# Two-layer transformer kernel: the spread of keys and queries moved between blocks, and the first attention's tiles, chunk order and masking changed

### What is the reference?

```python
x = x + 0.5 * _L0_ffn_ref(_layernorm(x), ...)
x = x + _L0_attn_ref(_layernorm(x), ...)      # the change acts here
x = x + 0.5 * _L0_ffn_ref(_layernorm(x), ...)
x = x + 0.5 * _L1_ffn_ref(_layernorm(x), ...)
x = x + _L1_attn_ref(_layernorm(x), ...)
x = x + 0.5 * _L1_ffn_ref(_layernorm(x), ...)

def _L0_attn_ref(x, Wq, bq, Wk, bk, Wv, bv, Wo, bo):
    # Q: 16 heads, K and V: 2 heads, 16 features each
    scores = jnp.einsum('bqkgd,bskd->bkgqs', Qg, K) / scale
    scores = jnp.where(causal, -jnp.inf, scores)
    attn = jax.nn.softmax(scores, axis=-1)
    out = jnp.einsum('bkgqs,bskd->bqkgd', attn, V).reshape(Bx, Tx, C)
    return out @ Wo + bo
```

### What was edited?

The second half's spreads are issued by the sync program of `attn0` instead of that of `qkv0`; the staging tile and its semaphores move to the outer scope. The order of pairs is now: group 0 with chunks ascending, then for chunks 3, 2, 1, 0 the other three groups each. Where the last piece of a row of keys is 128 or 256 wide, two heads share a bank and one reduction. In the transposed scores the diagonal is no longer masked by added products; after the exponential, GpSimd fills the masked part of the 128x4x128 block with zeros, and the weighing waits for that. The masks of the maxima tiles stay.

```diff
+def spread_pieces(sp, a, qs, ks, half, done):
+    tokens = slice(half * (T // 2), (half + 1) * (T // 2))
+    for n, (pq, pk) in enumerate(PAIRS0):
+        for r in range(2):
+            to = slice(r * HALF + n * D0, r * HALF + (n + 1) * D0)
+            sp.dma_start(qs[to, :, tokens],
+                         a["q0_scr"].rearrange("m (h two r) e t -> two r (m h) e t", two=2, r=D0)
+                         [r, :, :, pq, tokens]).then_inc(done, 16)
+            sp.dma_start(ks[to, :, tokens], a["k0_scr"].rearrange("(g r) e t -> r g e t", r=D0)
+                         [:, :, pk, tokens]).then_inc(done, 16)
...
-                for b in range(2):
-                    sp.wait_ge(stored[b], 48 * (i + 2))
-                sp.sem_inc(in_dram, 1)
-                tokens = bass.ds(i * (2 * CHUNK), 2 * CHUNK)
-                for n, (pq, pk) in enumerate(PAIRS0):
-                    for r in range(2):
-                        to = slice(r * HALF + n * D0, r * HALF + (n + 1) * D0)
-                        sp.dma_start(qs[to, :, tokens],
-                                     a["q0_scr"].rearrange("m (h two r) e t -> two r (m h) e t", two=2, r=D0)
-                                     [r, :, :, pq, tokens]).then_inc(spread[i], 16)
-                        sp.dma_start(ks[to, :, tokens], a["k0_scr"].rearrange("(g r) e t -> r g e t", r=D0)
-                                     [:, :, pk, tokens]).then_inc(spread[i], 16)
+                if i == 0:
+                    for b in range(2):
+                        sp.wait_ge(stored[b], 48 * 2)
+                    spread_pieces(sp, a, qs, ks, 0, spread[0])
...
+SLOT0 = CHUNK
+def max_pieces(j, qt):
+    length = (qt + 1) * P
+    rest = length % SLOT0
+    heads = min(2, SLOT0 // rest) if rest else 0
+    return [(j, qt, h, 1, k0, SLOT0) for k0 in range(0, length - rest, SLOT0) for h in range(QUAD)] \
+        + [(j, qt, h, heads, length - rest, rest) for h in range(QUAD if heads == 1 else heads)]
 class Attn0Plan:
 
 
 
-    chunks = [(g, c) for g in range(QUADS) for c in (range(CHUNKS) if g + 1 < QUADS else range(CHUNKS)[::-1])]
+    chunks = [(0, c) for c in range(CHUNKS)] + [(g, c) for c in range(CHUNKS)[::-1] for g in range(1, QUADS)]
     units = [(j, kt) for j, (g, c) in enumerate(chunks) for kt in range(CT * c + CT)]
-    tiles = [(j, CT * c + t, kc, h) for j, (g, c) in enumerate(chunks) for t in range(CT) for kc in range(c + 1)
-             for h in range(QUAD)]
+    SLOT, SLOTS = SLOT0, 3
+    tiles = [piece for j, (g, c) in enumerate(chunks) for t in range(CT) for piece in max_pieces(j, CT * c + t)]
...
+            for u, (j, kt) in enumerate(plan.units):
+                if plan.diagonal(u):
+                    off = (kt - CT * plan.chunks[j][1]) * P
+                    pool.wait_ge(exped, 2 + u * 2 + 2)
+                    block_of = prob[:, u % plan.RING, :, off:off + P]
+                    pool.affine_select(out=block_of, in_=block_of, compare_op=ALU.is_ge, fill=0.0, base=0,
+                                       pattern=[[0, QUAD], [1, P]], channel_multiplier=-1).then_inc(cut, 1)
...
+            for b in range(2):
+                sp.wait_ge(stored[b], 48 * 3)
+            spread_pieces(sp, a, qs, ks, 1, spread[1])
             for j, (g, c) in enumerate(plan.chunks):
-                sp.wait_ge(ring_used, BANKS + ring["rows", j] + 1)
+                sp.wait_ge(ring_used, SLOTS + ring["rows", j] + 1)
...
-                dve.tensor_reduce(part[:, qt, h, kc:kc + 1], ring_ps[:, i % BANKS, 0:w], AX.X, ALU.max) \
+                dve.tensor_reduce(part[:, qt, h:h + 2 * heads - 1:2, k0 // SLOT],
+                                  slot_of(i)[:, 0:heads * w].rearrange("p (h w) -> p h w", h=heads), AX.X, ALU.max) \
...
+                for e in range(heads):
+                    h = h0 + 2 * e
+                    rows = slice(h % 2 * HALF, h % 2 * HALF + MAX0)
+                    first = i % SLOTS * SLOT + e * w
+                    ins = pe.matmul(ring_ps[:, first:first + w], qs[rows, 2 * g + h // 2, qt * P:(qt + 1) * P],
+                                    ks[rows, g // 2, k0:k0 + w], start=True, stop=not diagonal)
+                    if diagonal:
+                        ins = masked(ring_ps[:, first + w - P:first + w], h % 2, MASK_QK)
...
-                                    stop=not diagonal)
-                if diagonal:
-                    for h in range(2):
-                        ins = masked(score_ps[:, pair, h, off:off + P], h, MASK_KQ)
+                                    stop=True)
...
+                if plan.diagonal(u):
+                    pe.wait_ge(cut, plan.diagonals_to(u))
```

More of the change, by code:

```diff
@@ L537, in _, with qkv0 @@
                 second_products(half)
-def qkv0(nc, k, a, w_pieces, v_aug, qs, ks, halves, spread):
+def spread_pieces(sp, a, qs, ks, half, done):
[8 more added lines that the diff above has]
+                         [:, :, pk, tokens]).then_inc(done, 16)
+def qkv0(nc, k, a, w_pieces, v_aug, qs, ks, halves, pieces, stored, spread):
     with ExitStack() as stack:
@@ L553, in qkv0 @@
         full = m.sb("full", [P, 3, CHUNK])
-        pieces = m.sb("pieces", [P, 2, 3, 2, CHUNK], F16)
         qk_ps = m.ps("qk_ps", [P, 3, CHUNK])
@@ L564, in qkv0 @@
         padded = m.sem("padded")
-        stored = [m.sem("stored0"), m.sem("stored1")]
-        in_dram = m.sem("in_dram")
         plain = m.sb("plain", [G0, T], F16)
@@ L678, in _ @@
                     ins.then_inc(v_done, 1)
+SLOT0 = CHUNK
[5 more added lines that the diff above has]
+        + [(j, qt, h, heads, length - rest, rest) for h in range(QUAD if heads == 1 else heads)]
 class Attn0Plan:
-    chunks = [(g, c) for g in range(QUADS) for c in (range(CHUNKS) if g + 1 < QUADS else range(CHUNKS)[::-1])]
+    chunks = [(0, c) for c in range(CHUNKS)] + [(g, c) for c in range(CHUNKS)[::-1] for g in range(1, QUADS)]
     units = [(j, kt) for j, (g, c) in enumerate(chunks) for kt in range(CT * c + CT)]
-    tiles = [(j, CT * c + t, kc, h) for j, (g, c) in enumerate(chunks) for t in range(CT) for kc in range(c + 1)
-             for h in range(QUAD)]
+    SLOT, SLOTS = SLOT0, 3
+    tiles = [piece for j, (g, c) in enumerate(chunks) for t in range(CT) for piece in max_pieces(j, CT * c + t)]
+    MOST = -(-T // SLOT)
     LAG = 2
     RING = 4
-    BANKS = 3
     BEHIND = 4
@@ L697, with diagonal, diagonals_to @@
     starts = [u for u, (j, kt) in enumerate(units) if kt == 0]
-    ends = [n + 1 for n, (j, qt, kc, h) in enumerate(tiles) if (qt % CT, kc, h) == (CT - 1, qt // CT, QUAD - 1)]
+    ends = [n + 1 for n, (one, after) in enumerate(zip(tiles, tiles[1:] + [(len(tiles),)])) if after[0] > one[0]]
     STEPS = len(units) + LAG
+    @classmethod
+    def diagonal(cls, u):
+        j, kt = cls.units[u]
+        return kt >= CT * cls.chunks[j][1]
+    @classmethod
+    def diagonals_to(cls, u):
+        return sum(cls.diagonal(v) for v in range(u + 1))
     @classmethod
@@ L743, in ring, with attn0 @@
         return {entry: i for i, entry in enumerate(order)}
-def attn0(nc, k, v_aug, qs, ks, halves, att, spread):
+def attn0(nc, k, a, v_aug, qs, ks, halves, att, stored, spread):
     plan = Attn0Plan
@@ L753, in attn0 @@
     ring = plan.ring()
-    UNITS, BANKS = len(plan.units), plan.BANKS
-    LATE = next(n for n, (j, qt, kc, h) in enumerate(plan.tiles) if qt >= TILES // 2)
+    UNITS, SLOT, SLOTS = len(plan.units), plan.SLOT, plan.SLOTS
+    LATE = next(n for n, (j, qt, h, heads, k0, w) in enumerate(plan.tiles) if qt >= TILES // 2)
     IDENT, MASK_QK, MASK_KQ = range(3)
@@ L758, in attn0 @@
         m = Core(nc, stack, "attn0_")
-        part = m.sb("part", [P, TILES, QUAD, CHUNKS])
+        part = m.sb("part", [P, TILES, QUAD, plan.MOST])
         mx = m.sb("mx", [P, P])
@@ L765, in attn0 @@
         score_ps = m.ps("score_ps", [P, 2, 2, CHUNK])
-        ring_ps = m.ps("ring_ps", [P, BANKS, CHUNK])
+        ring_ps = m.ps("ring_ps", [P, SLOTS * SLOT])
         o_ps = m.ps("o_ps", [P, CHUNK])
@@ L774, in attn0 @@
         exped = m.sem("exped")
+        cut = m.sem("cut")
         weighed = m.sem("weighed")
@@ L778, in attn0, with slot_of @@
         block = stack.enter_context(nc.Block())
+        def slot_of(i):
+            return ring_ps[:, i % SLOTS * SLOT:(i % SLOTS + 1) * SLOT]
         @block.gpsimd
@@ L799, in _ @@
         def _(dve):
-            dve.sem_inc(ring_used, BANKS)
+            dve.sem_inc(ring_used, SLOTS)
             dve.wait_ge(part_blank, 2)
             def reduce_max(n):
-                j, qt, kc, h = plan.tiles[n]
+                j, qt, h, heads, k0, w = plan.tiles[n]
                 c = plan.chunks[j][1]
-                w = min(CHUNK, (qt + 1) * P - kc * CHUNK)
                 i = ring["tile", n]
@@ L820, in reduce_max @@
                         dve.wait_ge(ring_done, ring["rows", j - 1] + 1)
-                    dve.wait_ge(ring_used, BANKS + i + 1)
+                    dve.wait_ge(ring_used, SLOTS + i + 1)
```

(31 more changed lines are left out.)

### What does the profiler show before the change?

The page is one execution under the profiler, slowest core; times in us unless marked ns, Lnnn a source line. Parts: engine busy times, 40 slices in busy tenths (PEclk is TensorE's granted clock), DMA queues, the critical chain, the costliest instruction groups (busy, mean ns, idle before and its releaser), DMA issues. The chain is left out here.

```text
span 2264.4 us, 44662 instructions
## 1 busy us (share of the span) xinstructions
PE 1980.6 (87%) x17088; PEld 1213.7 (54%) x17088; DVE 1665.9 (74%) x3520; ACT 1139.1 (50%) x1674; POOL 983.9 (43%) x854
## 2 busy tenths in 40 slices
PE   4669999998559979995899999999999999979898
PEld 3323333333445544442566666666666666768555
DVE  6569889984775668885887888878788888612665
ACT  1415666687424422331566666666666666710332
POOL 0000000000204415662587888877788888810132
PEclk8758999999759989996999999999999999989899
DMA  1240000000220003455387686657776674262000
GB/s 50 51 66 1 2 1 2 1 1 9 69 94 1 1 19 112 121 157 139 57 113 76 76 113 76 76 76 108 76 76 75 80 76 57 48 232 85 1 19 19
DMA packets 207235, 142.33 MB, mean 63 GB/s; under 512 B 128428, under 2 KB 181052, under 8 KB 202176
## 3 DMA queue, kind: packets, MB, share of 16 engines
q1 hardware_dynamic: 202768, 137.58, 35.6%
q10 hardware_dynamic: 4272, 2.10, 0.4%
HBM read 76.06 MB, written 46.53 MB: 54 GB/s over the span
## 5 line engine op out<-in xcount | busy, mean ns | idle before, releaser
L1702 POOL TENSOR_TENSOR attn_low<-attn_prob,attn_high 128x1024 f16<-128x1024 f32 (+2 forms) x448 | 604.6, 1369 | 168.0 <-ACT attn_prob L1818 159.5
L1818 ACT ACTIVATE attn_high<-attn_shift 128x1024 f16<-128x1024 f32 (+2 forms) x448 | 320.9, 716 | 321.1 <-DVE attn_shift L1774 252.2
L1870 PE MATMUL attn_o_ps<-attn_v,attn_high 128*128 128x129 f16 x2176 | 390.7, 220 | 36.3 <-DVE attn_att L1745 25.5
L816 DVE TENSOR_REDUCE attn_part<-attn_ring_ps 128x1 f32<-128x512 f32 (+3 forms) x640 | 349.2, 603 | 70.0 <-PE attn_ring_ps L891 56.5
L1871 PE MATMUL attn_o_ps<-attn_v,attn_high 128*128 128x128 f16 x2176 | 391.0, 221 | 1.2 <-issue 1.1
L1872 PE MATMUL attn_o_ps<-attn_v,attn_low 128*128 128x129 f16 x2176 | 390.1, 219 | 0.0
L1731 DVE TENSOR_REDUCE attn_part<-attn_max_ps 128x1 f32<-128x512 f32 x384 | 262.0, 686 | 102.3 <-PE attn_max_ps L1835 90.1
L878 ACT ACTIVATE attn_prob<-attn_score_ps 128x1024 f32<-128x1024 f32 (+3 forms) x320 | 269.5, 897 | 127.9 <-PE attn_score_ps L936 70.1
L1774 DVE TENSOR_TENSOR attn_shift<-attn_score_ps,attn_row 128x1024 f32<-128x1024 f32 (+1 forms) x376 | 304.1, 823 | 23.5 <-PE attn_score_ps L1851 17.8
L1818 ACT ACTIVATE attn_prob<-attn_shift 128x1024 f32<-128x1024 f32 (+2 forms) x448 | 316.2, 706 | 0.0
L1835 PE MATMUL attn_max_ps<-attn_kk,attn_q 128*128 128x512 f16 (+3 forms) x640 | 226.6, 356 | 43.8 <-DMA attn_kk<-qk_scr 15.4
(11 more groups left out here) (214 smaller groups left out, 3204.3 us busy)
## 6 DMA issues: line engine op xcount, KB each, us to landing
qk_scr<-qkv_qk SPq DMA_DIRECT2D x80, 256.0 KB, 2.8
attT_scr<-attn_attT SPq DMA_DIRECT2D x64, 256.0 KB, 2.6
wo_attT<-attT_scr SPq DMA_DIRECT2D x16, 1024.0 KB, 8.1
attn_row<-row_scr SPq DMA_DIRECT2D x62, 256.0 KB, 3.7
attn_q<-qk_scr SPq DMA_DIRECT2D x14, 1024.0 KB, 14.9
v_scr<-qkv_v SPq DMA_DIRECT2D x16, 256.0 KB, 3.2
a_qs<-q_scr SPq DMA_DIRECT2D x12, 256.0 KB, 9.2
f_wqkv_raw<-in_wqkv SPq DMA_DIRECT2D x1, 3072.0 KB, 10.6
```

Of the source, the lines that this page charges most:

```text
L816: dve.tensor_reduce(part[:, qt, h, kc:kc + 1], ring_ps[:, i % BANKS, 0:w], AX.X, ALU.max) \
L1702: ins = pool.tensor_tensor(low[:, u % plan.RING, s, off:CHUNK], prob[:, u % 2, s, off:CHUNK], high[:, u % plan.RING, s, off:CHUNK], ALU.su ...
L1818: ins = act.activation(out, shift[:, u % 2, s, off:CHUNK], ACT.Exp, scale=SCALE)
L1870: pe.matmul(o_ps[:, t, 0:VO], ph, vh, start=start, stop=False, skip_group_check=True)
```

### How long did it take before?

| | |
|---|---|
| median of the runs | 2260.91 us |
| the profiled execution's own time | 2266.24 us |
| span of its trace | 2264.4 us |
| busy over the span: TensorE, VectorE, ScalarE, GpSimd | 87%, 74%, 50%, 43% |
| first and last maxima product of `attn0` | 129.96 and 543.8 us |
| mean granted TensorE clock | 0.929 |

### Did it help?

Run time went down by 0.86%.

The changed kernel took 2240.28 us against 2262.16 us before: ratio 0.9914, 95% interval 0.9888 to 0.9940. (Of the four executions behind the 2262.16 us one took 7442.99 us; the ratio leaves it out, and the other three have the median 2260.91 us.) Timed again beside the experiments, the ratio was 0.9892 (0.9862 to 0.9922). The gain is about 20 to 26 us where 41 were forecast.

A forecast was written before the change was run, and what follows sets the result against it. The prediction took VectorE to bound the attention stage from 153 us until its maxima run out. Terms of 11 (start), 22 (order) and 8 us (fewer reductions) summed to 41 us, 2261 to 2220 us, range 2199 to 2247.

The forecast's parts named there:

- The new order of pairs: First attention's end: big chunks early, small ones last spread the maxima; about 22 of VectorE's 30 idle us come back.
- The earlier start of the attention: Seam before the first attention: first product lands near 119 us instead of 129.96, so 11 us are gained.
- The second half's spreads landed before they were needed: First attention: needed only after the first two chunks' maxima, 20 us later, when they should just have landed.
- Pairing narrow tiles: Maxima reductions on VectorE: 64 fewer, with an estimated 130 ns fixed part each, save 8 us.
- The masks off TensorE: Transposed scores: 512 mask products dropped, off the bound where VectorE is it, helping in diagonal units; no term given.
- the 3 us at which the kernel would have become slower: Diagonal units: a fill over 3 us makes 64 units wait, 77 us, ending near 2297 us; slower given 0.04.

The follow-up runs named there:

- the changed kernel's second trace: The changed kernel as it is, run again beside its neighbours on one chip: 2240.1 us, ratio 0.9892 to the kernel before.

### Why was the prediction right in direction and too large?

**The new order of pairs was to bring 22 us and brings 2 to 5.** This is the step that failed, and the main cause of the smaller gain: the forecast took VectorE as the bound wherever it was busy 89%, and its 30 us of idle time at the end as time to be had back by laying maxima there. With the new order alone put into the kernel before, the time was 2261.8 against 2266.3 us, ratio 0.9987 (0.9969 to 1.0006), and the units 24 to 159 of the attention's 160 (128 keys of one group and chunk each), which make up most of the stage, took 319.7 us instead of 321.5. With the old order put back into the changed kernel they took some 5 us longer, the falls of the granted clock allowed for. Two things were wrong. First, half of that idle time cannot be filled: by the plan the last pair's maxima end before its units start, and some 17 us of scores, exponentials and weighing must follow in any order; VectorE idled 15 us there before the change and 16 after it. Second, and mainly, a unit has a floor of its own close to VectorE's load. With every reduction cut to 128 columns, VectorE's work on the stage fell from 356 to 165 us, and the stage still took 368 us instead of 409, and its last 36 units took the same 72 us. In that kernel's timeline TensorE's weighing and scores and ScalarE's two exponentials follow each other in about 2.1 us; whether this exchange or TensorE's own work (busy for 352.49 of 369 us by modelled records) sets the floor is not fully separated. Near this floor, taking maxima out of one stretch gains little there: a full unit fell only from 2.48 to 2.24 us when its maxima fell from 3.75 to 3 tiles (a tile is one product by rows and its reduction), while VectorE was relieved of about 0.5 us, three quarters of a 0.68 us reduction. The gain in the emptied stretches is little more than what the filled ones pay, since the total of maxima is unchanged.

**The earlier start of the attention was to bring 11 us and brings 10 at the first product.** The block opens while the second half's stores are still on their way, and the first half's spreads then decide: the first product moved from 129.96 to 119.66 us. With only the spreads put back where they were, it stood at 132.15 us, and unit 24 started 14.7 and 9.7 us later than in the changed kernel's two traces. Run times show less of it, 2.5 to 7.6 us with overlapping intervals. The second half's spreads landed before they were needed: the last was issued at 129.15 us, and the first product on them ran at 142.68 us without a wait.

**Pairing narrow tiles was to bring 8 us and brings 8 to 11.** VectorE's reductions fell from 349.2 to 340.8 us, as forecast. With one head per reduction again, units 24 to 159 took 314.3 us. With 1.5 us taken off for a fall of the clock this is 11.2 us more than the 301.6 us that the changed kernel's units take at the full clock (read in the kernel with the spreads put back, whose units are the same).

**The masks off TensorE, valued at nothing, bring some 6.6 us.** With the mask products back and the fill gone, units 24 to 159 took 308.2 us instead of 301.6, both at the full clock. The forecast said they would help in diagonal units but gave that no term; the same floor would explain it, for there the products stood among TensorE's part of a unit. The fill takes 637 ns, less than the 1 us estimated and far from the 3 us at which the kernel would have become slower; the only wait put down to it in the changed kernel's trace is 0.3 us, at the last weighing.

**The sum.** Put back one at a time, pairs, masks and order cost 11.2, 6.6 and some 5 us in units 24 to 159. Together they brought less there, some 17 us (from 321.5 us, less 3 for a fall of the clock, to 301.6), so they overlap, and their sizes, from one or two traces each, are known to a few microseconds only. Between the trace of before and the changed kernel's second trace the stage's last turned output moved from 561.5 to 528.5 us: 10.1 us at the first product (129.96 to 119.84), 6.5 in the units before unit 24, 16.8 in units 24 to 159 as they stand in these traces, and 0.4 lost after them. These two executions differ by only 26.3 us (2266.24 and 2239.91), so 6.7 us of the 33.0 are lost again behind the stage. Nearly all of that stands in the second layer's attention, which the change does not touch, before and after:

```profile
1049.30:1990.00 940.70, 874.82 (x9088) 610.88 (x9088) 764.53 (x1598) 613.99 (x960) 743.24 (x575) 0.98 0.63 79
...
1016.60:1964.20 947.60, 877.61 (x9088) 612.67 (x9088) 764.04 (x1599) 613.95 (x960) 743.05 (x575) 0.98 0.61 79
```

In the changed kernel's first trace this attention took 944.6 us, and with the reductions cut to 128 columns 951.5. The granted clock was low in it for 31.6 us before and 41.3 us after; at 1.5 us per 3.4 us of low clock, as measured in the units, that is an estimate of 4 of the 6.9 us. Why the rest is lost stays open. The first comparison's gain, about 21 us, is smaller than the second's, and its trace shows why in part: the granted clock fell for 10 us in the middle of the units, and that pair took 42.3 us against 37.8 in the second trace.

The measured time lies in the range given, in part by luck. The term for the order was 17 to 20 us too high and 4 to 7 us were lost behind the stage, while the masks, valued at nothing, and the pairs came out higher than forecast.

The Trainium skill, page "Perfetto Trace Analysis", section "Optimization Strategy", says that performance may be improved by interleaving regimes whose most-contended engine differs. Here that brought 2 to 5 us, and the two regimes lay within 16% of each other (2.48 us a unit at 3.75 tiles, 2.13 at 2.25).

### What carries over to other kernels?

Before pricing an engine's idle time as recoverable, ask how long the loop would take if that engine did nothing: read it from stretches that have less of its work (before the change the units between 479.7 and 537.3 us, with VectorE busy for 43.01 of 57.6 us, took 2.1 us each off the diagonal, against 2.5 in the full stretches), and price the change by the difference to that floor. Work spread more evenly over a loop pays only as far as the engine's load lies above the floor in the dense stretches and below it in the sparse ones. Time that a queue program's waits hold a barrier closed, in contrast, came back in these traces up to the next thing the stage needed (10 us at the first product, waiting for the first half's spreads). A stage that ends earlier need not shorten the kernel by as much: of 33.0 us at the end of this one 26.3 were left at the end of the kernel.

### What did the runs show of the hardware?

In the stretch from 120 to 160 us of the changed kernel's second trace TensorE's granted clock was 0.50, the 1.2 GHz level, though the engine was busy 38.90 of 40 us; the whole low stretch ran from 108.9 to 160.1 us, and in the kernel before from 111.6 to 190.1 us. Later falls come at different places in each execution: in the two traces of the same changed kernel they sum, within the units and with the rest of the first stretch, to 48.7 and 22.2 us, and the stage took 418 and 409 us. A single profile of this kernel therefore does not tell differences of a few microseconds unless stretches at the full clock are compared.

GpSimd's select-and-fill of 128 x 4 x 128 f32 elements in place took 637 ns, less than half of the 1368 ns of its 128x1024 tensor operation in the same trace.
